# Orders of their own for the first and last groups, reordered regular lists, and waits removed at 35 places

### What is the reference?

```python
# tokens: a filtered window of 8 frames, projected to 64 features; 248 tokens
h = relu(einsum('blfd,fd,fdk->blk', windows(x), filt, W) + b_k)
# attention: a delta-rule recurrence over the 248 tokens, one 64 x 64 state per sequence
def step(S, inp):
    sa = einsum('bvk,bk->bv', S, -kk_t)
    S = S * dec_t[:, None, :] + sa[:, :, None] * b_t[:, None, :] + v_t[:, :, None] * k_t[:, None, :]
    return S, einsum('bvk,bk->bv', S, r_t)
h = h + attention(layernorm(h))      # r, w, k, v, a, g from six mixes of x and x shifted by a token
# feed-forward: 8 experts of width 128, all computed, the two best weighted by their gates
for e in range(8):
    y = y + (gelu(xn @ W1[e] + b1[e]) @ W2[e] + b2[e]) * w_full[..., e, None]
h = h + y
```

### What does the change do?

Three things are done. First, each of the four compute engines gets a list `opening` for iterations 0 to 2 and a list `closing` for iterations 15 to 18, in which the calls stand in an order of their own; `iteration` is kept for iterations 3 to 14. Second, the order within `iteration` is changed on PE, ACT and DVE: some calls are exchanged with their neighbours and some move further (PE and DVE below; DVE's `finish` now closes a list where it opened the next). Third, waits are taken out at 35 places, mostly where another wait or an earlier call of the same engine already implies them; two waits are added, in `turn_x` and in `head_bonus`. The arithmetic is unchanged. The diff is cut to its core.

```diff
+++ after.py
...
                 if h == 0:
                     if exists(shifted(q, -2)):
                         pe.wait_ge(S["h2_ready"], nth(shifted(q, -2), "h2_ready"))
+                    elif later(q):
+                        pe.wait_ge(S["x1T_ready"], nth(before(q), "x1T_ready"))
                     pe.wait_ge(S["x_loaded"], nth(q, "x_loaded"))
                 else:
                     pe.wait_ge(S["xT_ready_v"], nth(q, "xT_ready_v"))
...
                 if 0 in taps:
                     if part == 0:
                         pe.wait_ge(S["x_summed"], nth(q, "x_summed"))
-                    if part == 1:
-                        pe.wait_ge(S["xT_ready_v"], nth(q, "xT_ready_v"))
-                        pe.wait_ge(S["xT_ready_s"], nth(q, "xT_ready_s"))
-                        if exists(shifted(q, -3)):
-                            pe.wait_ge(S["ffn_ready"], nth(shifted(q, -3), "ffn_ready"))
                 w = (wconv[:, ::2, :], w_diff, w_step)[part]
                 count = (4, 4, 5)[part]
                 at = (0, 0, T)[part]
...
             def project_wa(q):
                 if later(q):
-                    pe.wait_ge(S["st_ready"], nth(before(q), "st_ready"))
                     pe.wait_ge(S["o_ready"], nth(before(q), "o_ready"))
                 pe.wait_ge(S["mix_w"], nth(q, "mix_w"))
                 pe.wait_ge(S["mix_a"], nth(q, "mix_a"))
...
             def read_and_bias(q, p):
                 if q is not None:
-                    if later(q):
-                        pe.wait_ge(S["st_ready"], nth(before(q), "st_ready"))
-                        pe.wait_ge(S["r_ready"], nth(before(q), "r_ready"))
                     pe.wait_ge(S["mix_r"], nth(q, "mix_r"))
                     for r in range(2):
                         last = mm(filled(bank[1][dup[r], :]), block(W_R, r), filled(xm[dup[r], M_R, :]), start=True, stop=True)
                     last.then_inc(S["r_proj"], 1)
                 if p is not None:
-                    if exists(shifted(p, 2)):
-                        pe.wait_ge(S["conv_summed"], nth(shifted(p, 2), "conv_summed"))
-                    if exists(shifted(p, 1)):
-                        pe.wait_ge(S["bonus_ready"], nth(shifted(p, 1), "bonus_ready"))
                     pe.wait_ge(S["gatesT_ready"], nth(p, "gatesT_ready"))
                     for r in range(2):
                         mm(filled(bank[7][dup[1 - r], :]), b_down[dup[r], :], filled(gateT[dup[r], :]), start=True, stop=False,
...
             @of_quad
             def out_proj(q):
-                if exists(shifted(q, 1)):
-                    pe.wait_ge(S["x1T_ready"], nth(shifted(q, 1), "x1T_ready"))
                 pe.wait_ge(S["og_ready"], nth(q, "og_ready"))
                 for c in range(NCH):
                     last = mm(bank[6][:, c * P:(c + 1) * P], ogT[:, c * P:(c + 1) * P], bd[:, W_O, :], start=True, stop=True)
...
             def turn_xn(q):
                 if later(q):
-                    pe.wait_ge(S["act_done"], nth(before(q), "act_done", 2 * EXPERTS - 1))
                     pe.wait_ge(S["out_ready"], nth(before(q), "out_ready"))
                 pe.wait_ge(S["ln2_done"], nth(q, "ln2_done"))
                 turn(bank[4], cent2, "xn_turned")
...
             def up(q, e):
                 if e == 0:
-                    pe.wait_ge(S["xn_ready"], nth(q, "xn_ready"))
                     pe.wait_ge(S["top"], nth(q, "top", 1))
                     if exists(shifted(q, 1)):
                         pe.wait_ge(S["hats_ready"], nth(shifted(q, 1), "hats_ready"))
-                    else:
-                        pe.wait_ge(S["h2_ready"], nth(q, "h2_ready"))
                 else:
                     pe.wait_ge(S["act_done"], nth(q, "act_done", 2 * e))
                 for a in range(2):
...
+            def opening():
+                turn_x(0, 0)
+                turn_x(0, 1)
+                conv(0, 0, range(0, 2))
+                conv(0, 0, range(2, 4))
+                conv(0, 1, range(0, 2))
+                conv(0, 1, range(2, 4))
+                conv(0, 2, range(0, 2))
+                conv(0, 2, range(2, 5))
+                turn_h(0)
+                turn_x1(0)
+                turn_x(1, 0)
+                late_weights()
+                project_wa(0)
+                turn_x(1, 1)
+                project_wk(0)
+                read_and_bias(0, None)
+                norms(0)
+                conv(1, 0, range(0, 2))
+                project_v(0)
+                project_g(0)
+                turn_inverse_norms(0)
+                conv(1, 0, range(2, 4))
+                projections_3(0)
+                conv(1, 1, range(0, 2))
+                scores(0, 0)
+                scores(0, 1)
+                conv(1, 1, range(2, 4))
+                scores_n(0)
+                conv(1, 2, range(0, 2))
+                x_first(0)
+                level_y(0, 0)
+                conv(1, 2, range(2, 5))
+                level_z(0, 0)
+                hat(0, 0, bh)
+                level_y(0, 1)
+                level_t(0, 0)
...
+                up(QUADS - 2, 5)
+                down(QUADS - 2, 3)
+                out_proj(QUADS - 1)
+                up(QUADS - 2, 6)
+                down(QUADS - 2, 4)
+                up(QUADS - 2, 7)
+                down(QUADS - 2, 5)
+                down(QUADS - 2, 6)
+                down(QUADS - 2, 7)
+                turn_ffn(QUADS - 2)
+                turn_xn(QUADS - 1)
+                router(QUADS - 1)
+                up(QUADS - 1, 0)
+                up(QUADS - 1, 1)
+                gates(QUADS - 1)
+                up(QUADS - 1, 2)
+                read_and_bias(None, QUADS - 1)
+                down(QUADS - 1, 0)
+                down(QUADS - 1, 1)
+                up(QUADS - 1, 3)
+                down(QUADS - 1, 2)
+                up(QUADS - 1, 4)
+                up(QUADS - 1, 5)
+                down(QUADS - 1, 3)
+                down(QUADS - 1, 4)
+                up(QUADS - 1, 6)
+                up(QUADS - 1, 7)
+                down(QUADS - 1, 5)
+                down(QUADS - 1, 6)
+                down(QUADS - 1, 7)
+                turn_ffn(QUADS - 1)
...
             def iteration(i):
...
                 conv(q0, 2, range(0, 2))
                 conv(q0, 2, range(2, 5))
                 level_y(q1, 4)
+                hat(q1, 0, bh)
                 level_t(q1, 3)
-                hat(q1, 0, bh)
                 turn_h(q0)
+                hat(q1, 1, kh)
+                level_z(q1, 4)
                 chunk_r(q1, 0)
-                level_z(q1, 4)
-                hat(q1, 1, kh)
                 chunk_bonus(q1)
                 chunk_sa(q1, 0)
                 chunk_state(q1, 0)
+                gates(q2)
                 chunk_o(q1, 0)
                 chunk_r(q1, 1)
-                gates(q2)
                 chunk_sa(q1, 1)
+                chunk_o(q1, 1)
                 chunk_state(q1, 1)
-                chunk_o(q1, 1)
                 up(q2, 0)
                 chunk_r(q1, 2)
                 turn_x1(q0)
...
                 chunk_o(q1, 2)
                 chunk_r(q1, 3)
                 chunk_sa(q1, 3)
+                chunk_o(q1, 3)
                 up(q2, 1)
-                chunk_o(q1, 3)
                 if i == 0:
                     late_weights()
+                project_wa(q0)
                 read_and_bias(q0, q2)
-                project_wa(q0)
                 project_wk(q0)
+                down(q2, 0)
                 up(q2, 2)
                 norms(q0)
-                down(q2, 0)
-                project_g(q0)
+                down(q2, 1)
                 project_v(q0)
                 up(q2, 3)
-                down(q2, 1)
+                project_g(q0)
+                down(q2, 2)
                 turn_inverse_norms(q0)
+                up(q2, 4)
                 projections_3(q0)
-                up(q2, 4)
-                down(q2, 2)
                 head_norm(q1)
                 down(q2, 3)
                 up(q2, 5)
                 scores(q0, 0)
                 scores(q0, 1)
+                out_proj(q1)
+                scores_n(q0)
                 up(q2, 6)
-                down(q2, 4)
-                scores_n(q0)
-                out_proj(q1)
                 level_y(q0, 0)
                 x_first(q0)
+                down(q2, 4)
                 down(q2, 5)
                 level_z(q0, 0)
                 up(q2, 7)
...
             @of_quad
             def move_h(q):
-                if exists(shifted(q, -2)):
-                    act.wait_ge(S["h2_ready"], nth(shifted(q, -2), "h2_ready"))
...
                 act.wait_ge(S["up_done"], nth(q, "up_done", n + 1))
                 if e >= 2:
                     act.wait_ge(S["down_done"], nth(q, "down_done", e - 1))
-                elif later(q):
-                    act.wait_ge(S["down_done"], nth(before(q), "down_done", EXPERTS - 1 + e))
```

(214 more changed lines are left out.)

703 lines of the change are left out of this document (665 added, 38 removed).

### Where does the old version spend its time?

How to read it: one execution, slowest core, us unless ns; L and a number is a source line. 1 busy time by engine, 2 the same in 40 slices (tenths; PEclk the granted TensorE clock), 3 DMA queues, 4 the chain that set the end, 5 groups by cost and what they waited for, 6 DMA issues and landing times.

```text
span 1061.2 us, 36069 instructions
## 1 busy us (share of the span) xinstructions
PE 920.0 (87%) x15878; PEld 538.3 (51%) x15878; DVE 782.6 (74%) x1676; ACT 548.1 (52%) x1010; POOL 142.4 (13%) x93
## 2 busy tenths in 40 slices
PE   3677899999998999999999999999999999998654
PEld 2354655547464655546364555646464554646221
DVE  2537679696978879696978879696878869696632
ACT  1335266464646456474646556474746556464422
POOL 2101121011112110111112111111112111110100
PEclk9598999999999999999999999999999999999967
DMA  3000042431515132331515142241614243141442
GB/s 129 2 22 2 22 113 55 100 89 44 149 33 152 36 109 60 96 98 40 153 32 143 44 105 66 84 109 33 160 32 133 52 99 73 45 129 31 142 120 60
DMA packets 68699, 84.77 MB, mean 80 GB/s; under 512 B 18624, under 2 KB 35008, under 8 KB 68544
## 3 DMA queue, kind: packets, MB, share of 16 engines
q1 hardware_dynamic: 68544, 82.47, 28.7%
HBM read 77.87 MB, written 4.59 MB: 78 GB/s over the span
## 4 chain that ended last, share of the span: by engine, by line
PE 62%; ACT 16%; DVE 9%; issue 8%; POOL 2%; DMA 1%; POOLq 0%; SPq 0%; ACTq 0%; DVEq 0%
PE psum L426 9%; PE psum L776 9%; PE psum L390 8%; PE psum L783 7%; PE psum L599 4%; PE psum L567 3%; PE psum L614 3%; ACT hid L1065 3%; DVE hid L1439 3%; PE psum L665 2%; POOL x_sum L361 2%; ACT L1065 2%; ACT L1000 2%; PE psum L470 2%; ACT XT L1023 2%
## 5 line engine op out<-in xcount | busy, mean ns | idle before, releaser
L1065 ACT ACTIVATE hid<-psum,rest 128x496 f32<-128x496 f32 x256 | 162.7, 678 | 96.4 <-PE psum L783 81.9
L1439 DVE TENSOR_TENSOR hid<-hid,gate_in 128x496 f32<-128x496 f32 x256 | 163.3, 666 | 21.8 <-DMA gate_in<-gate_rows 11.8
L776 PE MATMUL psum<-xnT,w_up 64*128 64x496 f32 x512 | 144.5, 642 | 25.0 <-ACT hid L1065 24.9
L783 PE MATMUL psum<-hid,rest 128*64 128x496 f32 x512 | 135.2, 608 | 5.6 <-DVE hid L1439 3.7
L367 POOL TENSOR_TENSOR st<-st,first 128x8 f32<-128x8 f32 x32 | 58.2, 1817 | 534.4 <-DVE st L1178 534.4
L776 PEld LDWEIGHTS psum<-xnT,w_up 64*128 64x128 f32 x512 | 39.2, 187 | 77.9 <-ACT hid L1065 71.3
L1016 ACT COPY X<-psum 128x512 f32<-128x512 f32 x64 | 37.5, 586 | 61.3 <-PE psum L614 61.3
L1321 DVE TENSOR_TENSOR Y<-psum,rest 128x512 f32<-128x512 f32 x80 | 55.1, 689 | 17.0 <-PE psum L599 17.0
L1212 DVE SCALAR_TENSOR_TENSOR xm<-delta,first,x1T 128x512 f32<-128x512 f32 x96 | 67.3, 745 | 0.0
L599 PEld LDWEIGHTS psum<-X,NA 64*64 64x64 f32 x2560 | 45.1, 134 | 39.5 <-ACT X L1016 25.4
L1331 DVE COPY sa<-psum 128x128 f32<-128x128 f32 x64 | 18.7, 292 | 58.3 <-PE psum L665 58.3
(11 more groups left out here) (207 smaller groups left out, 2006.5 us busy)
## 6 DMA issues: line engine op xcount, KB each, us to landing
gate_in<-gate_rows SPq DMA_DIRECT2D x128, 512.0 KB, 5.2
xin<-in_x SPq DMA_DIRECT2D x16, 512.0 KB, 4.2
out<-y SPq DMA_DIRECT2D x64, 62.0 KB
front<-in_front SPq DMA_DIRECT2D x1, 865.0 KB, 5.9
rest<-in_rest SPq DMA_DIRECT2D x1, 601.0 KB, 6.9
w_up<-in_up SPq DMA_DIRECT2D x1, 512.0 KB, 7.7
gate_rows<-gateT SPq DMA_DIRECT2D x32, 16.0 KB
first<-in_first SPq DMA_DIRECT2D x1, 336.0 KB, 4.4
```

Source lines behind the costliest of these rows:

```text
L776: mm(filled(bank[4 + a]), w_up[dup[a], e, :], filled(xnT[dup[a], :]), start=True, stop=True).then_inc(S["up_done"], 1)
L783: last = mm(filled(bank[7][dup[a], :]), w_down[:, e, :], filled(hid[:, e % 2, a, :]), start=False, stop=(e == EXPERTS - 1), skip_group_che ...
L1065: activation(filled(hid[:, e % 2, a, :]), filled(bank[4 + a]), ACT.Gelu, bias=b_up[:, e:e + 1]).then_inc(S["act_done"], 1)
L1439: tt(filled(hid[:, e % 2, a, :]), filled(hid[:, e % 2, a, :]), filled(gate_in[:, e % GATE_SLOTS, a, :]), ALU.mult).then_inc(S["weighted"], 1)
```

### What were the times without the change?

| what | value |
|---|---|
| time, median of 3 runs (lowest to highest) | 1063.34 us (1061.74 to 1066.1) |
| the profiled execution's own time | 1063.01 us |
| its span | 1061.2 us |
| PE (TensorE) busy | 920.0 us, 87% |
| DVE (VectorE) busy | 782.6 us, 74% |
| ACT (ScalarE) busy | 548.1 us, 52% |
| POOL (GpSimd) busy | 142.4 us, 13% |
| share of the chain that ended last | PE 62%, ACT 16%, DVE 9%, issue 8%, POOL 2%, DMA 1% |
| granted clock, mean | 0.965 |

### What was expected?

TensorE was taken to bound the kernel, busy 55.69 of 60.0 us per regular group. Savings of 13 (opening), 6 (closing) and 6 (regular stretch) summed to 25 us, from 1063.3 to 1038 us, range 1020 to 1053 us.

### What happened to the run time?

| kernel | median, lowest to highest (us) | span of the profiled execution | twelve regular rounds | last part |
|---|---|---|---|---|
| before | 1063.9, 1061.74 to 1068.06 (8 runs) | 1061.2 | 720.8 | 155.8 |
| after | 1057.88, 1052.87 to 1059.36 (8 runs) | 1056.9 | 727.1 | 162.3 |

The account below looks back on a forecast made before the run.

Parts of the forecast that it names:

- -13 (opening): First two group boundaries: later groups' convolutions and turning fill the holes, saving 8 us and 5 us, 13 us in all.
- -6 (twelve regular rounds): Regular stretch: reordered lists and removed waits touch single TensorE holes, saving 0.5 us of each 60.0, twelve times: 6 us.
- -6 (closing): Last groups: gates behind two up-projections hide a 5.0 us wait, and another 1 us of short waits closes: 6 us.
- 6.4 us hole behind the first layer norm: Opening: a TensorE hole of 6.37 us in the first group, to be filled with the second group's convolution and turning.
- the strongest risk at 2 us a round: Regular rounds: VectorE's group-norm centring and variance behind more gate products, chain 2 us later per group, 24 us, ending near 1070.
- The waits: Regular stretch: most removed waits were met long before and cost TensorE nothing while matmuls are queued.
- the 5.0 us wait: Closing: TensorE's wait for the last group's gates, to be hidden by placing them behind two up-projections.

### Why was the prediction wrong?

The prediction had the direction, and 25 us where 6 came. Its sum had three terms of -13 (opening), -6 (twelve regular rounds) and -6 (closing). The traces show -17.1, +6.3 and +6.5.

- **The opening was right, and undersized.** Putting the second group's convolution into the first group's holes, and the third's into the second's, was said to give 8 + 5 us. The fourth group now starts at 167.5 us instead of 184.6, so it gave 17.1. Two things in it were in no term of the sum, which is luck: 1.5 us lie ahead of the first group's convolution, where ACT's first table load (1.28 us) had stood in the way of a copy and no longer does, and TensorE's granted clock rose with the filled holes (0.94 from 37.3 to 99.9 us, where it was 0.75 and 0.88 in the first two rounds). What the clock gave wasn't measured by itself. The 6.4 us hole behind the first layer norm is as long as it was, though the forecast counted on work being put into it.
- **The regular rounds went the other way.** The first step that failed is the 0.5 us taken off each of twelve rounds, from TensorE's holes alone: ten of them took 60.5 us where they had taken 60.04. Of the three engines' lists the one that mattered most was ScalarE's (ACT): a one-element activation of Exp moved from between two exponentials to between two GELUs, and each round loads two activation tables more, of 1.28 us each. With that one call put back the round went to 60.15 us, so the call cost 0.35 us a round, 4.2 of the 6.3 us lost (kernel: 1054.12 us, ratio 0.9899). With the old lists of all three engines the round took 59.96 us, 0.08 less than before the change (kernel: 1051.4 us, ratio 0.9859). The order of VectorE, which the prediction named as the strongest risk at 2 us a round, and the other orders together cost the remaining 0.19 us; no one of them was tried by itself. Two rounds of 60.73 and 61.42 us make up about 1 us more, and were as regular as the others in the two kernels just named.
- **The waits** were judged rightly: with all 35 put back a round took 60.57 instead of 60.50 us, and the kernel 1059.45 us, within the scatter of the change.
- **The closing went the other way, by two things.** The second step that failed is the 6 us taken off it; the last part became 6.5 us longer. The first cause is the supply of code, which the prediction did not think of. The closing lists bring the gates of the last group but one ahead of the last recurrence, so that eight loads of 512 KB (the first at 961.1 us) start just before TensorE's densest stretch of short matmuls. The DMA engines were 86% busy, no packet of instructions came for 4.7 us, and TensorE stood still for 3.03 us, until 2.5 us after the next packet's start, and then ran at half clock for some 6. With those loads cut to 16 of 512 columns, and no instruction of the compute engines changed, the last part fell from 162.3 to 155.6 us and the kernel to 1051.78 (ratio 0.9897). That is the main cause of the closing's loss; but even so the last part is no shorter than before (155.8 us), and the forecast gain is missing.
- **The second is the wait that only moved.** Putting the last group's gates behind two up-projections was said to hide the 5.0 us wait for them. That wait did go. But the products behind it need the gates' way through DRAM: the first came 7.2 us after the copy of the turned gates was done (1012.89 to 1020.07 us; 7.1 us before the change), and only one up-projection and the bias matmuls were left to fill that time, since two up-projections had been spent. TensorE's wait for gate products in the last group rose from 1.4 to 7.5 us. The forecast took TensorE's 5.0 us idle for time that could be won; but in the chain that ended last before the change the turned gates are followed by their store and by 8.66 us of a gate load, and that way isn't shortened by a matmul put ahead of it. From the last normalised input to the end it was 49.3 us before and 51.6 in the kernel with the small loads; with the closing lists left out and the gates first again it was 48.6, and the whole kernel took 1046.51 us (ratio 0.9823). That the gates' place alone makes these 3 us wasn't tried: an exchange of one later up-projection with a down-projection gave 0.8 us.

So the main cause of the small gain is that 12.8 of the new opening's 17.1 us were given back: 4.2 by table loads in the regular rounds, and 5.7 by a stall of code supply and its clock in the closing lists, with the rest in the other orders and in two longer rounds. By removing one at a time the kernel took 1054.12 and 1051.78 us against 1057.88; both together weren't run.

### What carries over to other kernels?

When lists are reordered for the engine that is busiest, read the others' lists for what an order costs by itself: a call that needs another activation table is cheap beside its kind (0.2 us here) and takes two loads anywhere else (2.82 us with the call). A wait that is moved behind other work is gained only if what it releases is not itself waited for; follow it through its DMA to its last user before counting it. And be wary of large loads just ahead of a stretch of many short matmuls: it is there that TensorE uses up its code fastest (28 matmuls a microsecond ahead of the hole, and 17 on the average of a regular round).

### What did the runs show of the hardware?

- A TensorE hole without any wait, at the same instruction in four kernels that share the closing list up to there, of 3.0, 3.6, 0.8 and 3.0 us; it vanished with the traffic (DMA share 0.86 to 0.02). How long it is differs between kernels and executions: the runs of the changed kernel spread over 6.5 us, and those of the kernel with the small loads over 1.1 us. That the hole makes the spread is argued, as only one execution of each was profiled.
- In seven holes of 0.8 to 3.6 us, in five kernels, TensorE went on 2.3 to 2.6 us after a packet of the instruction queue had started; an eighth, of 0.83 us, had no such packet near it. There are 125 such packets for 31,756 matmuls and weight loads, one for every 254.
- The clock fell from 1.00 to 0.50 behind a hole of 3.1 us, and the four bias matmuls took 1.86 us instead of 1.00. The clock cost about as much as the hole: 9.60 - 3.88 = 5.72 us in all, of which 3.03 are the hole. Behind the hole of 0.84 us the clock stayed at 1.00.
- Taking waits out or putting them in shifts where such a hole falls. With the 35 waits back the 3.6 us hole came at another instruction, in the matmuls that read the state, and a regular round had one of 2.5 us.
